# Block 0 in two halves, turned features ahead of second products, router weights side by side, expert biases in split strips, residual rows by block

**Profiler page.** How to read it: one execution, slowest core, us unless ns; L and a number is a source line. 1 busy time by engine, 2 the same in 40 slices (tenths; PEclk the granted TensorE clock), 3 DMA queues, 4 the chain that set the end, 5 groups by cost and what they waited for, 6 DMA issues and landing times.

```text
span 1158.3 us, 14914 instructions
## 1 busy us (share of the span) xinstructions
PE 961.7 (83%) x5196; PEld 829.6 (72%) x5196; DVE 749.5 (65%) x1420; ACT 564.5 (49%) x1116; POOL 383.5 (33%) x417
## 2 busy tenths in 40 slices
PE   1968589887688887878863658999999999999996
PEld 1857467666576766766752547889988899899996
DVE  6676578776758777767856885766555555555544
ACT  2600155445345554545612235556745566666663
POOL 0156566666656666666666200000000000000000
PEclk9987698988988889988885768999999999999999
DMA  7543344343333443434455210000000000000012
GB/s 211 94 131 110 103 120 122 116 112 116 111 107 103 123 117 103 124 105 119 123 167 165 89 36 27 1 2 1 28 1 1 28 29 1 28 1 1 1 37 75
DMA packets 51018, 89.35 MB, mean 77 GB/s; under 512 B 10207, under 2 KB 34131, under 8 KB 50923
## 3 DMA queue, kind: packets, MB, share of 16 engines
q0 software_dynamic: 19168, 53.80, 17.1%
q1 hardware_dynamic: 31755, 34.34, 9.9%
HBM read 81.42 MB, written 6.68 MB: 76 GB/s over the span
## 4 chain that ended last, share of the span: by engine, by line
PE 52%; DVE 17%; ACT 11%; another core or an unknown queue 10%; issue 9%; DMA 1%; DVEq 1%; SPq 0%; ACTq 0%; POOL 0%; POOLq 0%
PE bank L909 12%; PE bank L910 11%; PE bank L911 11%; PE bank L785 4%; PE bank L831 3%; DVE G L1250 2%; PE bank L711 2%; PE bank L820 2%; ACT junk L512 2%; DVE oh L1227 2%; PE bank L838 1%; PE bank L976 1%; DMA x_in<-in_x 1%; ACT TT_odd L531 1%
## 5 line engine op out<-in xcount | busy, mean ns | idle before, releaser
L442 POOL DMA_INDIRECT G<-projected_rows,src_l x391 | 374.6, 958 | 215.8 <-issue 108.2
L1531 DVE TENSOR_TENSOR hil<-hid,hil 128x1024 fp32r<-128x1024 f32 (+2 forms) x112 | 122.0, 1089 | 196.9 <-ACT hil L652 196.8
L642 ACT ACTIVATE hid<-bank,faff 128x512 f32<-128x512 f32 (+2 forms) x224 | 158.8, 722 | 152.4 <-PE bank L911 150.3
L785 PE MATMUL bank<-G,oh 128*128 128x264 f32 x782 | 193.3, 404 | 29.1 <-DVE G L1250 15.3
L785 PEld LDWEIGHTS bank<-G,oh 128*128 128x128 f32 x782 | 155.2, 200 | 60.3 <-issue 17.3
L909 PE MATMUL bank<-ew,hil 128*128 128x256 f32 (+1 forms) x400 | 113.5, 284 | 1.5 <-DVE feat_rows L1543 1.5
L910 PE MATMUL bank<-ew,hil 128*128 128x256 f32 (+1 forms) x400 | 113.1, 283 | 0.0
L911 PE MATMUL bank<-ew,hil 128*128 128x256 f32 (+1 forms) x400 | 113.0, 282 | 0.0
L652 ACT CAST hil<-hid 128x1024 fp32r<-128x1024 f32 (+2 forms) x112 | 105.2, 940 | 9.5
L1250 DVE TENSOR_TENSOR G<-G,bank 128x3072 f32<-128x3072 f32 (+1 forms) x33 | 109.1, 3306 | 0.0
L909 PE MATMUL bank<-frh,ew 128*128 128x512 f32 (+2 forms) x224 | 85.5, 382 | 12.0 <-DVE frl L1507 11.9
(11 more groups left out here) (308 smaller groups left out, 1721.4 us busy)
## 6 DMA issues: line engine op xcount, KB each, us to landing
dstb<-targets SPq DMA_DIRECT2D x30, 384.0 KB
G<-projected_rows,src_l POOLq DMA_INDIRECT x391
projected_rows<-sums SPq DMA_DIRECT2D x25, 132.0 KB, 4.3
x_in<-in_x SPq DMA_DIRECT2D x3, 1024.0 KB, 8.4
U<-in_x SPq DMA_DIRECT2D x24, 128.0 KB
out<-feat_rows SPq DMA_DIRECT2D x24, 128.0 KB
TT<-in_W SPq DMA_DIRECT2D x8, 256.0 KB
wqkv<-in_W SPq DMA_DIRECT2D x8, 256.0 KB
```

Of the source, the lines that this page charges most:

```text
L442: g.indirect_dma_start(out=G[slot][:, c, :], out_offset=None, in_=table[:, :], in_offset=bass.IndirectOffsetOnAxis(ap=src_l[:, grp, c:c + ...
L642: A.activation(hid[layer][:, m, 0:cols], bank[2 * layer + m][:, 0:cols], ACT.Relu, bias=faff[:, 2 * layer + 1, j:j + 1], scale=faff[:, 2 * ...
L785: ins = T.matmul(b_seg[g % 2][:, 0:ROW], oh[g % 2][:, c, :], G[g % SLOTS][:, c, :], start=(c == 0), stop=(c == ch - 1))
L1531: V.tensor_tensor(hidl[layer][par][:, :, 0:cols], hid[layer][:, :, 0:cols], hidh[layer][par][:, :, 0:cols].bitcast(F32), ALU.subtract).the ...
```

**Starting point.**

| what | before |
|---|---|
| median time | 1156.47 us |
| the profiled execution's own time | 1160.06 us |
| its span | 1158.3 us |
| PE busy in the span | 961.7 us (83%) |
| DVE, ACT busy | 749.5 us (65%), 564.5 us (49%) |
| PE idle before products that read the split features, until DVE has made the rest (`frl`) | 11.9 us in 6 waits, the longest 4.6 |
| PE busy, 660 to 680 us, 700 to 800 us (per 20 us) | 8.05, 18.8 to 19.9 |
| PE busy, 840 to 1158 us (318 us) | 309.1 us |
| distance of the starts of 512-column products, 694 to 696 us and 702 to 706 us | 0.23, 0.43 us |
| granted TensorE clock, 680:700, 700:720, 720:740, 740:760, 840:1158 | 0.76, 0.74, 1.00, 0.91, 0.99 |

**Computes.**

```python
xn = _layernorm(x)
x = x + gnn(xn) + mix(xn)                 # mix ends in tanh(n) * ft / n, a factor per node
z = _layernorm(x)
w = softmax(z @ Wr + br)                  # (N, 8)
h = relu(bn1(z @ W1[e] + b1[e]))          # per expert e
h = relu(bn2(h @ W2[e] + b2[e]))
y = h @ Wo[e] + bo[e]
x = x + sum over e of w[:, e] * y
```

**Change tried.** Block 0 is handled in two pieces of two tiles: normalization, turning (transposes) and the first product of step 0 are cut so. TensorE turns the features of the next block before `second` of an even step, not after it, and ACT and DVE take them in the same place. The router's weights, rounded part and rest, lie side by side (16 columns), so that one product of the rounded features serves both; DVE adds the two halves. The expert biases are added by one single-pass product for each tile of 32 rows (gates' rounded part, their rest, and the gates again, against the biases' rounded part and rest), in the place of a plain product of two tiles; the steps are 16 to 22 in the place of 15 to 21. The scaling of the mixing result is on ACT for each tile, and DVE adds `x` one block at a time; `x` is loaded again by block. Two buffers of the second hidden layer moved to where the sums of the first 8 tiles were, so that the wait for all residual rows is no longer needed.

```diff
+            def rows_back(b):
+                first_ = FIRST_TILE[b]
+                whole_ = min(BLOCK_TILES[b], NT - 1 - first_)
+                src = a["x"][first_ * P:(first_ + whole_) * P, :].rearrange("(t p) f -> p t f", p=P)
+                sp.dma_start(xst[b % 2][:, 0:whole_, :], src).then_inc(x_back[b % 2], 16)
+                if whole_ < BLOCK_TILES[b]:
+                    sp.dma_start(xst[b % 2][0:LASTN, whole_, :], a["x"][(NT - 1) * P:N, :]).then_inc(x_back[b % 2], 16)
...
-            for q in range(4):
-                for j in range(4):
-                    row = (q * 4 + j) * NX
-                    sp.dma_start(bo4[row:row + NX, j * F:(j + 1) * F], a["bo"]).then_inc(s["bo_in"], 16)
+            for q in range(STRIPS):
+                for part in range(3):
+                    row = q * STRIP + part * NX
+                    sp.dma_start(bo_raw[row:row + NX, :], a["bo"]).then_inc(s["bo_in"], 16)
+            for b in range(2, BLOCKS):
+                sp.wait_ge(s["rows_added"], b - 1)
+                rows_back(b)
...
+            def scaled(t):
+                A.activation(mixed[:, t], mixed[:, t], ACT.Identity, scale=nd["ff"][:, t:t + 1]).then_inc(s["scaled"], 1)
...
                     A.activation(nd["t1"], nd["n"], ACT.Tanh).then_inc(s["th_out"], 1)
                     act.preload_act_table_set("natural_log_exp_and_others")
+                    act.wait_ge(s["ff_ready"], 1)
+                    for tt in range(FIRST_TILE[2]):
+                        scaled(tt)
+                if g == NT + MIX0 + 3:
+                    for tt in range(FIRST_TILE[2], NT):
+                        scaled(tt)
                 if g == NG - 2:
                     for e in range(2):
                         for m in range(3):
                             split_weights(e, m)
...
             rstd(0)
             norm2(0)
-            features_of(0)
             rstd(1)
+            features2(*HALVES[0][0], 0)
+            norm2(1)
+            features2(*HALVES[0][1], 1)
             hidden(0, 0)
-            norm2(1)
-            softmax(0)
+            rstd(2)
+            norm2(2)
+            features_of(1)
             total = NX * BLOCKS
             for n in range(total):
...
                 if n in SPLIT:
                     split_weights(*SPLIT[n])
+                if n == 0:
+                    softmax(0)
+                if not odd and 0 < b < BLOCKS - 1:
+                    features_of(b + 1)
                 if odd and b + 2 < BLOCKS:
-                    rstd(b + 2)
+                    rstd(b + 3)
                 if odd and b + 1 < BLOCKS:
                     softmax(b + 1)
                 hidden(n, 1)
-                if not odd and b + 1 < BLOCKS:
-                    features_of(b + 1)
                 if odd and b + 2 < BLOCKS:
-                    norm2(b + 2)
-                if n == RAMP:
+                    norm2(b + 3)
+                if n == SHARE - 2:
+                    act.wait_ge(s["gates"], BLOCKS)
+                    A.copy(g3[:, :, 0:NX].bitcast(F32R), gate[:, :, :])
+                    A.copy(g3[:, :, 2 * NX:3 * NX].bitcast(F32R), gate[:, :, :])
+                    act.wait_ge(s["bo_in"], 16 * 3 * STRIPS)
+                    A.copy(bo_hi.bitcast(F32R), bo_raw).then_inc(s["g3_hi"], 1)
+                if n == SHARE:
                     act.wait_ge(s["gt_tr"], 1)
-                    A.copy(gT[:, 0:P], bank[6][:, 0:P])
-                    A.copy(gT[0:NT * NX - P, P:2 * P], bank[6][0:NT * NX - P, P:2 * P]).then_inc(s["gt_ready"], 1)
+                    A.copy(gT3[:, 0:4 * P], bank[6][:, 0:4 * P])
+                    A.copy(gT3[:, 4 * P:6 * P], bank[7][:, 0:2 * P])
+                    A.copy(gT3[0:STRIP, 6 * P:7 * P], bank[7][0:STRIP, 2 * P:3 * P]).then_inc(s["gt_ready"], 1)
 
 
...
-                    o = bank[7][:, j * NX:(j + 1) * NX]
+                    o = bank[7][:, j * 2 * NX:(j + 1) * 2 * NX]
                     for k in range(KC):
-                        T.matmul(o, FRH[:, k, rows], wrh[:, k, :], start=(k == 0), stop=False)
-                        T.matmul(o, FRH[:, k, rows], wrl[:, k, :], start=False, stop=False)
-                        ins = T.matmul(o, FRL[:, k, rows], wrh[:, k, :], start=False, stop=(k == KC - 1))
+                        T.matmul(o, FRH[:, k, rows], wr2[:, k, :], start=(k == 0), stop=False)
+                    for k in range(KC):
+                        ins = T.matmul(o[:, 0:NX], FRL[:, k, rows], wrh[:, k, :], start=False, stop=(k == KC - 1))
                 ins.then_inc(s["lg_mm"], 1)
...
             def first(n):
                 e, b = STEPS[n]
                 cols, par = columns(b), e % 2
+                start = FIRST_TILE[b] * P
                 if b == 0:
                     weights(e, 0)
-                if e == 0:
-                    pe.wait_ge(s["frl_ready"], FIRST_TILE[b] + BLOCK_TILES[b])
-                nodes_ = slice(FIRST_TILE[b] * P, FIRST_TILE[b] * P + cols)
+                parts = [(t * P, (t + c) * P) for t, c in HALVES[0]] if n == 0 else [(0, cols)]
                 need(pe, s["h1_r"], n * KC)
-                for m in range(KC):
-                    w = slice(m * P, (m + 1) * P)
-                    for k in range(KC):
-                        ins = split_product(bank[m][:, 0:cols], ew[:, par, 0, 0, k, w], ew[:, par, 1, 0, k, w],
-                                            FRH[:, k, nodes_], FRL[:, k, nodes_], k)
-                    ins.then_inc(s["h1_mm"], 1)
+                for lo, hi in parts:
+                    if e == 0:
+                        pe.wait_ge(s["frl_ready"], -(-(start + hi) // P))
+                    nodes_ = slice(start + lo, start + hi)
+                    for m in range(KC):
+                        w = slice(m * P, (m + 1) * P)
+                        for k in range(KC):
+                            ins = split_product(bank[m][:, lo:hi], ew[:, par, 0, 0, k, w], ew[:, par, 1, 0, k, w],
+                                                FRH[:, k, nodes_], FRL[:, k, nodes_], k)
...
+            def gates_turned():
+                flat = g3_all[:, :]
+                pe.wait_ge(s["g3_in"], 1)
+                for i in range(TURNS):
+                    rows = min(P, NT * STRIP - i * P)
+                    ins = T.transpose(bank[6 + i // 4][0:rows, i % 4 * P:(i % 4 + 1) * P], flat[:, i * P:i * P + rows], ident[:, :])
+                ins.then_inc(s["gt_tr"], 1)
+
             def shares(i):
-                flat = gate[:, :, :].rearrange("p t e -> p (t e)")
-                if i == 0:
-                    pe.wait_ge(s["gates"], BLOCKS)
-                    T.transpose(bank[6][:, 0:P], flat[:, 0:P], ident[:, :])
-                    T.transpose(bank[6][0:NT * NX - P, P:2 * P], flat[:, P:NT * NX], ident[:, :]).then_inc(s["gt_tr"], 1)
-                    return
                 if i == 1:
                     pe.wait_ge(s["gt_ready"], 1)
-                    pe.wait_ge(s["bo_in"], 256)
-                for n in range(2 * i - 2, min(2 * i, len(PAIRS))):
-                    t, tiles = PAIRS[n]
-                    row = t * NX % P // 32 * 32
-                    rows = min(32, NT * NX - t // 4 * 32)
-                    need(pe, s["x2b"], n - 1)
-                    c = t % 4 * F
-                    T.matmul(bank[6 + n % 2][:, 0:tiles * F], gT[row:row + rows, t * NX // P * P:(t * NX // P + 1) * P],
-                             bo4[row:row + rows, c:c + tiles * F], start=True, stop=True).then_inc(s["bo_mm"], 1)
+                for t in range(4 * i - 4, min(4 * i, NT)):
+                    need(pe, s["x2b"], t - 1)
+                    row = t % STRIPS * STRIP
+                    T.matmul(bank[6 + t % 2][:, 0:F], gT3[row:row + STRIP, t // STRIPS * P:(t // STRIPS + 1) * P],
+                             bo_split[row:row + STRIP, :], start=True, stop=True).then_inc(s["bo_mm"], 1)
 
...
                     first(n + 1)
                 if odd and b + 1 < BLOCKS:
                     scores(b + 1)
-                second(n)
                 if not odd and b + 1 < BLOCKS:
                     turns_of(b + 1)
+                second(n)
                 if n >= 1:
                     third(n - 1)
-                if RAMP <= n < RAMP + 8:
-                    shares(n - RAMP)
+                if n == SHARE:
+                    gates_turned()
+                if SHARE < n < SHARE + 8:
+                    shares(n - SHARE)
             third(total - 1)
 
...
-            def with_rows(t):
-                dve.wait_ge(x_back[t % XS], 16 * (t // XS + 1))
-                V.scalar_tensor_tensor(out=mixed[:, t], in0=mixed[:, t], scalar=nd["ff"][:, t:t + 1],
-                                       in1=xst[:, t % XS, :].rearrange("p (c n) -> p c n", c=KC), op0=ALU.mult, op1=ALU.add).then_inc(s["m_ready"], 1)
+            def add_rows(b):
+                n = BLOCK_TILES[b]
+                partial = FIRST_TILE[b] + n == NT
+                m = mixed[:, FIRST_TILE[b]:FIRST_TILE[b] + n]
```

(163 more changed lines are left out.)

3 lines of the change are left out of this document (2 added, 1 removed).

**Effect.** New time over old: 1.0035, so close to no change.

The changed kernel is a little slower: 1160.04 us (median of 42 runs, 1153.03 to 1163.56) against 1156.56 us for the kernel before (median of 42 runs, 1146.85 to 1159.63), a ratio of 1.0035 with a 95% interval of 1.0022 to 1.0049. The profiled execution of the changed kernel took 1156.23 us, span 1154.4, one of its shorter ones. It came to the last edge groups 10.4 us earlier than the profiled execution of the kernel before (622.49 us against 632.87 for the exponentials that precede them), before any of the changed stages; so the two spans must not be subtracted, and stages are compared by their own length.

The account below looks back on a forecast made before the run. Bound: an in-order DVE, ACT and PE chain until the first expert product, then TensorE. Terms 2 + 4 + 6 + 4 + 5.5 - 6 - 1 gave about 14.5 us gain, to 1142 us (1130 to 1153).

Parts of the forecast that it names:

- the last edge groups: Before the first expert product: DVE loses twelve residual additions, 4.9 us, and gains a 1.2 us block addition; 2 us gained.
- block 0: Block 0 in halves: first product begins on two tiles near 677.5 instead of 682.1; 4 us gained.
- turning the features ahead of the second products: After block 0: removes TensorE's waits, 7.3 us in sum; 6 us gained, and 4 for the clock.
- the router: Router products: 16 matmuls a block remain of 24, 25 tiles save 50 of 0.11 us; 5.5 us gained.
- the term for the expert biases: Bias steps: the third product waits behind output additions, six steps end 1.1 us later; 6 us lost, 1 for transposes.
- the way to a slower kernel: Six bias stalls each lower the clock, losing 4 us each; delayed exponentials eat early gain; near 1162 us, slower 0.06.
- The 4 us for the clock: After block 0: fewer waits avoid the lower clock, matmuls at 0.43 us against 0.23; 4 us gained.

**Why the prediction was wrong.**

The prediction forecast 1142 us, 14.5 less than before, from gains of 2 us in the last edge groups, 4 in block 0, 10 from turning the features ahead of the second products (6 of waits, 4 of clock), 5.5 from the router, and losses of 7 from the expert biases. The kernel became slower, 1160.04 us against 1156.56, ratio 1.0035 (1.0022 to 1.0049).

**The main cause: the expert biases.** The changed kernel makes four bias products a step in two banks of PSUM, the memory in which TensorE leaves its sums. The third may overwrite its bank only when DVE has added the first one, and DVE adds it in program order behind the four output additions of the step. TensorE sat idle 13.4 us in six such waits, the longest 2.8 us, and the stage with the bias steps grew from 64.98 to 84.11 us. With two bias products a step in the place of four, in thirteen steps, no product waits for its own step; the stage then took 55.75 us, and the kernel 1135.39 us, 0.9849 of the kernel before (0.9807 to 0.9892). With the biases done as before and all else changed, the stage took 64.90 us and the kernel 1143.86, 0.9898 (0.9867 to 0.9929). So four products a step cost the stage 28.4 us against two, or 25.3 us when the 3.1 us that two a step add to later steps are counted. By the stages the new products, two a step, are cheaper than the old ones by 9.2 - 3.1 = 6.1 us; in the kernels' times the two intervals still overlap.

**The failed step: the term for the expert biases, 6 us lost in waits and 1 in transposes, left the clock out.** The prediction said: "A step then ends near 3.0 us, 1.1 later than before, in six steps: 6 us lost". This wait was seen and nearly sized right. From the first bias product of a step to the next first product the seven steps took 20.1 us (3.13, 3.18, 2.92, 3.38, 3.35, 3.78, 0.31) against 12.1 before (six of 1.91 and one of 0.63): 8.0 lost, 6 foretold. The seven transposes take 0.7 us, 1 foretold. What the sum left out is the clock: it was 1.00 in this stage before and 0.86 in the changed kernel (0.83 from 830 to 890 us), and first products that started 0.23 us apart started 0.43 apart after a wait, the lower of the two levels (1.2 and 2.4 GHz). Without transposes and bias products the stage is 84.11 - 0.7 - 20.1 = 63.3 us (63.4 before rounding), against 55.75 - 0.7 - 7 x 0.31 = 52.9 us for the same work with two products a step, and 64.98 - 12.1 = 52.9 us before, both at a clock of 1.00. These 10.5 us are the price of the clock, more than the 8.0 that the waits themselves added. The starts of the single products say the same: about 65 of 311 ran at the lower pace, 10.5 us more in all than with two products a step.

The prediction had this mechanism, but only as the way to a slower kernel, with a chance of 6%, and put it at nothing in the sum. The trace of before showed both cases: matmuls 0.43 us apart after a wait of 3.53 us, and a clock of 1.00 after one of 1.67 us (at 805.58 us). The foretold stalls of 2 to 3 us lay between, so a part of that price belonged in the sum. The slow way's own figure, 1162 us, came close to the measured one partly by luck: it took 4 us for each stall, where 10.5 / 6 = 1.75 were measured, and the loss of the whole early gain, which mostly came. The Trainium skill, "TensorE: Matmul & The Clock Gate", section "A second HAM failure mode: psum-queue depth-cycling", tells of a kernel in which short idle times between groups of matmuls, from cycling through PSUM banks, make the clock swing between its two levels. The trace agrees for the bias steps: with six waits of about 2.2 us, some 12 us apart, the mean clock was 0.86. It was 1.00 around the waits of 2.00 and 2.49 us in the ramp. The page "Perfetto Trace Analysis", section "Optimization Strategy", of the Trainium skill says that the same gap repeating on the engine that should be saturated can mean too few buffers; the run with two products for the two banks bears that out.

**The second failed step: 6 us of waits saved by turning the features ahead of the second products.** The five waits for the split features after block 0, 7.3 us, did vanish. But TensorE now comes to the transposes before ACT has normalized the rows, and waits there 12.4 us in eight waits, one of 4.05 us. The prediction priced the waits that go and not those that come. The ramp from the end of block 0's first product to the bias steps shrank from 155.19 to 149.34 us, 5.9 us, and the router products alone account for 5.7 of that (the sum of their seven stretches went from 16.3 to 10.6 us). So all else in the ramp nets nothing, as a sum of three parts: the waits are 5.1 us longer, the transposes take 1.6 us more (4.4 before, 6.0 afterwards, from start to start without the waits), and the lower clock costs 6.7 us less. By the starts of the first, second and third products, about 50 ran at the lower pace before, for 9.2 us more than at the full one, and 13 afterwards, for 2.5; the granted clock of the ramp went from 0.95 to 0.98. The 4 us for the clock thus came, and more, and the waits took them back. With the turned features of blocks 2 to 6 put back behind the second products, the waits for normalization shrank to 1.0 us and 8.8 us of waits for the split features and 4.6 for other results took their place; the ramp was 2.0 us longer, and the kernel took 1166.29 us, slower than the changed one by some 0.6%. The order of the changed kernel is thus the better one, but the wait belongs to the making of the features on DVE and ACT, and an order on TensorE only chooses where it is met. The trace shows a link of it: at the 4.05 us wait DVE was done with the values for the normalization at 693.43 us, TensorE ran idle from 693.91, and ACT normalized only from 696.82, because in its program order a wait for the softmax input (2.96 us, until 694.27) and the hidden layer of the step (694.41 to 696.91) stand first. ACT is thus the link that came last there, by its order. At the 2.00 us wait it was the same 3.4 us (DVE done at 756.88, ACT from 760.29). Whether normalizing earlier on ACT would shorten the ramp was not tried, nor what the additions of `x` by block cost (1.2 us a block on DVE in the ramp, where before they stood for the most part ahead of it).

**What was right.** Block 0: from the weighting of its rows to the end of its first product 14.30 us in the place of 19.34, 5.0 gained, 4 foretold; with the same code there the two kernels with other bias products took 14.29 and 15.71 us and the one with the transposes moved back 15.11, so the gain is 3.6 to 5.0. The router: 5.7, 5.5 foretold. The last edge groups: from ACT's last exponentials before the tanh to the weighting of the rows it took 34.7 us before, and 33.7, 32.9, 32.9 and 31.3 us in the four kernels with the new rows: 2.0 gained on average, 2 foretold; the four differ by 2.4 us and the figure of before is from one execution, so the 2 us are not shown more closely than that. All stages together: 2.0 + 5.0 + 5.9 + 0.8 - 19.1 = -5.4 us, a loss of 5.4, and the times say a loss of 2.5 to 5.7 (the interval of the ratio). Of the 19.9 us between the forecast gain of 14.5 and this loss, the bias term is 12.1 (10.5 of them the clock) and the turned features 9.8; block 0, the router and the rest came out 2.0 better.

**What to carry to other kernels.**

A product that is handed to a slower engine needs as many places in PSUM as a step makes of them, or fewer products a step: look not only at the pace of the consumer but at what stands before it in its program order. On an engine that is otherwise saturated, price a wait of 2 us as a range: here six of them, 13.4 us in all, cost 10.5 us more by the clock, and two others of 2.00 and 2.49 us cost nothing more. The upper end belongs in the sum with a chance, not only among the rivals. When a stage waits for work on other engines, moving the consumer earlier moves the wait; look in the program order of those engines for what stands ahead of the producer.

**What the hardware showed that was not expected.**

Waits of 1.9 to 2.8 us, each followed by some 8 to 10 us of work, went with a granted clock of 0.83 over 60 us, though each was shorter than the 3.53 us wait that the prediction had gone by; in these steps TensorE had nothing but four short products and the wait for 2.9 to 3.8 us. In the ramp of the same execution the clock stayed at 1.00 through waits of 2.00 and 2.49 us, 18 us apart; what makes the difference was not tried. After one wait all twelve first products (867.44 to 872.73 us) and three of the second ones ran at the lower level; after another (the step at 844.72) the first eight of the twelve ran at the full one and the last four, from 846.23 on, at the lower one. Two executions of the same bias code differed in this stage by 2.7 us (84.11 and 86.78) at clocks of 0.86 and 0.82, while the stages without such waits agreed to 0.2 us from kernel to kernel (64.98 and 64.90; 250.46, 250.31 and 250.46).
